# Attention phases of a five-phase graph network: the pair loop skewed by one graph, wider score and copy instructions, and elementwise work put on GpSimd

### What does this kernel compute?

```python
# L0: masked attention, 12 heads of 32
scores = einsum(q, k) / sqrt(32) + beta * adj
scores = where(adj > 0, scores, -9e15)
x = layernorm(x + softmax(scores) @ v)
x = layernorm(x + two_graph_convolutions(x, adj))              # L1
# L2: biased attention, 12 heads, output projection
scores = einsum(q, k) * 384 ** -0.5 + (adj + adj)
p = softmax(scores), zero where all scores of a row are 0
x = layernorm(x + (p @ v) @ Wo.T + bo)
x = layernorm(x + graph_convolution(x, adj))                   # L3
```

### Which lines change?

In both attention phases:

- the scores of graph 0 of the next pair, their first maxima and exponentials move into the step of this pair, ahead of the v projections; the input rows are transposed a step earlier, behind the transposes of graph 1, and `x` is loaded three pairs ahead;
- the four score banks are one tensor, and `take_scores`, `max_scores`, `copy_probT` and `copy_probT_rest` each work on two banks in one instruction; VectorE copies half of the transposed probabilities of both graphs;
- GpSimd computes the mask (in L0), adds `x` (in L0), scales all probabilities (in L2) and normalises both graphs in one go, a subtraction and a multiplication over 128x768.

```diff
 # TensorE, attention: one step
-   transpose_rows(ph, i + 1, o, ...)
-   weigh_values(I - 1, R0 - 2, o, 1)
-   scores(I, s, 0)
-   mix_heads(I - 1, 1)
-   opening_qk(J, 0, q_in_psum, ...)
-   scores(I, s, 1)
-   opening_qk(J, 1, k_in_psum, ...)
-   transpose_prob(I, 0)
-   opening_v(J, 0)
-   opening_v(J, 1)
-   weigh_values(I, R0, s, 0)
-   transpose_prob(I, 1)
-   mix_heads(I, 0)
+   scores(I, s, 1, i)
+   opening_q(J, 0)
+   mix_heads(I - 1, 1)
+   opening_q(J, 1)
+   transpose_prob(I, 0, False)
+   opening_k(J, 0)
+   opening_k(J, 1)
+   weigh_values(I, R0, s, 0, is_first(i))
+   scores(J, o, 0, i + 1)
+   opening_v(J, 0)
+   opening_v(J, 1)
+   transpose_prob(I, 1, not opening)
+   opening_rows(i + 2, J + 1, s)
+   mix_heads(I, 0)
+   weigh_values(I, R0, s, 1, False)
 # ScalarE, attention
+                    exps(I, 0, (2,))
+                    copy_att(I - 1, 1)
+                    exps(I, 0, (3,))
+                    exps(I, 1, (0,))
+                    opening_q(J, o, 0)
+                    exps(I, 1, (1,))
+                    opening_q(J, o, 1)
+                    copy_probT(I, 0)
+                    exps(I, 1, (2, 3))
+                    opening_k(J, o, 0)
+                    opening_k(J, o, 1)
+                    copy_att(I, 0)
+                    exps(J, 0, (0, 1))
+                    copy_probT(I, 1)
 # VectorE, attention
+                    opening_xT(J, 0)
+                    opening_xT(J, 1)
+                    unmix(i - 1, I - 1, o, 0)
+                    gate_rows(i, I, 0)
+                    take_scores(I, s, 1, 0)
+                    att_low(I - 1, 1)
+                    max_scores(I, 1, 0)
+                    take_scores(I, s, 1, 1)
+                    softmax_rcp(i, I, 0, 1)
+                    max_scores(I, 1, 1)
+                    unmix(i - 1, I - 1, o, 1)
+                    gate_rows(i, I, 1)
+                    softmax_rcp(i, I, 1, 0)
+                    copy_probT_rest(I, 0)
+                    row_stats, row_mean of pair i - 1, both graphs
+                    opening_k(J, o, 0)
+                    opening_k(J, o, 1)
+                    softmax_rcp(i, I, 1, 1)
+                    att_low(I, 0)
+                    take_scores(J, o, 0, 0)
+                    max_scores(J, 0, 0)
+                    take_scores(J, o, 0, 1)
+                    opening_v(J, o, 0)
+                    max_scores(J, 0, 1)
+                    opening_v(J, o, 1)
+                    softmax_rcp(i + 1, J, 0, 0)
+                    copy_probT_rest(I, 1)
 # VectorE: scores of two banks at once
-                        score[g][:, r], SCORE_BANKS[r][:, 0:D].rearrange("p (m q) -> p m q", m=C),
+                        score[g][:, rs, :, :].rearrange("p r m q -> p (r m) q"), score_psum[:, rs, 0:D],
 # GpSimd, attention: one step
+                    scale_prob(i, I, 0, 0)
+                    scale_prob(i, I, 0, 1)
+                    opening(i + 1, J, o)
+                    add_bo(i, s)
+                    add_x(ph, i - 1, o)
+                    scale_prob(i, I, 1, 0)
+                    scale_prob(i, I, 1, 1)
+                    normalise(ph, i - 1)
 # GpSimd: normalisation of a pair
+                nc.gpsimd.tensor_tensor(y_pair[:, :, :], y_pair[:, :, :], y_mv_pair[:, :, 0:1].to_broadcast([128, 2, D]),
+                                        ALU.subtract).then_inc(y_centred, 1)
+                nc.gpsimd.tensor_tensor(y_out_pair[:, :, :], y_pair[:, :, :], y_rstd_pair[:, :].unsqueeze(2).to_broadcast([128, 2, D]),
+                                        ALU.mult).then_inc(result_ready, 2)
```

More of the change, by code:

```diff
@@ L102, in build @@
         adj_in = [sb(f"adj_in{s}", [128, 2, N]) for s in range(2)]
-        y = [sb(f"y{g}", [128, D]) for g in range(2)]
+        y_pair = sb("y", [128, 2, D])
         y_stats = [sb(f"y_stats{g}", [128, 6]) for g in range(2)]
[L105 to L108, removed]
+        y_mv_pair = sb("y_mv", [128, 2, 2])
+        y_var_pair = sb("y_var", [128, 2])
+        y_rstd_pair = sb("y_rstd", [128, 2])
+        y_out_pair = sb("y_out", [128, 2, D])
+        y = [y_pair[:, g, :] for g in range(2)]
+        y_mv = [y_mv_pair[:, g, :] for g in range(2)]
+        y_var = [y_var_pair[:, g:g + 1] for g in range(2)]
+        y_rstd = [y_rstd_pair[:, g:g + 1] for g in range(2)]
+        y_out = [y_out_pair[:, g, :] for g in range(2)]
         xT_hi = sb("xT_hi", [128, C, G2], FP32R)
@@ L163, in build @@
         c_rs = [sb(f"c_rs{g}", [128, 3]) for g in range(2)]
-        bank = [ctx.enter_context(nc.psum_tensor(f"bank{n}", [128, 512], FP32)) for n in range(8)]
+        score_psum = ctx.enter_context(nc.psum_tensor("score_psum", [128, 4, 512], FP32))
+        bank = [score_psum[:, n, :] for n in range(4)]
+        bank += [ctx.enter_context(nc.psum_tensor(f"bank{n}", [128, 512], FP32)) for n in range(4, 8)]
         SCORE_BANKS = bank[0:4]
@@ L305, in _ @@
             load_x(PHASES[0], 1, 1)
+            load_adj(PHASES[0], 1, 1)
             for ph in PHASES:
+                ahead = 3 if ph["kind"] == "attention" else 2
                 if ph["r"] is not None:
                     load_res(ph, 0, 0)
+                if ahead == 3:
+                    load_x(ph, 2, 0)
                 def step(i, s):
[L311 to L315, removed]
+                    if not isinstance(i, int) or i + ahead < PAIRS:
+                        load_x(ph, i + ahead, (s + ahead) % 2)
+                    elif i + ahead - PAIRS < 2 and ph["p"] + 1 < len(PHASES):
+                        load_x(PHASES[ph["p"] + 1], i + ahead - PAIRS, (s + ahead) % 2)
+                    if not isinstance(i, int) or i + 2 < PAIRS:
+                        load_adj(ph, i + 2, s)
+                    elif ph["p"] + 1 < len(PHASES):
+                        load_adj(PHASES[ph["p"] + 1], i + 2 - PAIRS, s)
                     if is_first(i):
@@ L323, in step @@
                         load_res(ph, i + 1, 1 - s)
-                run_pairs(sp, step)
+                step(0, 0)
+                step(1, 1)
+                with sp.Fori(1, PAIRS // 2 - 2) as half:
+                    step(2 * half, 0)
+                    step(2 * half + 1, 1)
+                for i in range(PAIRS - 4, PAIRS):
+                    step(i, i % 2)
                 for g in range(2):
@@ L379, in wide, with opening_half, opening_q, opening_k @@
                     return last
[L381 to L387, removed]
+                def opening_half(weight, half, in_psum):
+                    for n, m in enumerate(((0, 1), (2,))[half]):
+                        last = wide(PROJ_BANKS[half][:, n * G2:(n + 1) * G2], weight, m)
+                    last.then_inc(in_psum, 1)
+                def opening_q(J, half):
+                    if half == 0:
+                        pe.wait_ge(xT_hi_ready, 2 * J + 2)
+                        pe.wait_ge(xT_lo_ready, 2 * J + 2)
+                    opening_half(0, half, q_in_psum)
+                def opening_k(J, half):
+                    pe.wait_ge(q_ready, 2 * J + half + 1)
+                    opening_half(1, half, k_in_psum)
                 def opening_v(J, g):
-                    hold(pe, k_ready, 2 * J + 1 + g)
                     steps = [(a, b, c) for c in range(C) for a, b in (("hi", "hi"), ("hi", "lo"), ("lo", "hi"))]
@@ L395, in opening_v, with scores @@
                     last.then_inc(v_in_psum, 1)
-                def scores(I, s, g, first=False):
+                def scores(I, s, g, at):
                     n = 2 * I + g
[L401 to L404, removed]
+                    if g == 0:
+                        pe.wait_ge(k_ready, 2 * I + 2)
+                    if is_first(at) and g == 0:
+                        if before:
+                            pe.wait_ge(self_ready, 2 * PAIRS * (before["k"] + 1))
+                    elif is_first(at):
+                        pe.wait_ge(scores_ready, 2 * n)
+                    else:
+                        pe.wait_ge(probT_ready, n - 1)
+                        pe.wait_ge(probT_rest_ready, n - 1)
                     for m in range(C):
@@ L424, in transpose_prob @@
                             pe.wait_ge(exp_ready, R * n + r + 1)
[L425 to L432, removed]
+                        elif r % 2 == 0:
+                            pe.wait_ge(prob_ready, 2 * (n - 2 * PAIRS * k) + r // 2 + 1)
+                        if r % 2 == 0:
+                            if closing:
+                                pe.wait_ge((probT_ready, probT_rest_ready)[r // 2], n)
+                            else:
+                                pe.wait_ge(scores_ready, 2 * (n + 1) + r // 2 + 1)
                         for m in range(C):
@@ L470, in mix_heads, with opening_rows, prologue, step @@
                     last.then_inc(mixed_in_psum, 1)
-                def step(i, s, main=True):
+                def opening_rows(j, J, s):
+                    transpose_rows(ph, j, s, PROJ_BANKS, [[(v_ready, 2 * J - 1)], [(v_ready, 2 * J)]])
```

(151 more changed lines are left out.)

255 lines of the change are left out of this document (87 added, 168 removed).

### What did one profiled run look like?

How to read it: one execution, slowest core, us unless ns; L and a number is a source line. 1 busy time by engine, 2 the same in 40 slices (tenths; PEclk the granted TensorE clock), 3 DMA queues, 4 the chain that set the end, 5 groups by cost and what they waited for, 6 DMA issues and landing times.

```text
span 2791.7 us, 73929 instructions
## 1 busy us (share of the span) xinstructions
PE 2633.5 (94%) x21504; PEld 2420.4 (87%) x21504; DVE 2479.8 (89%) x6384; ACT 1581.3 (57%) x5457; POOL 1247.4 (45%) x1931
## 2 busy tenths in 40 slices
PE   7999999989999999999999999999999989999998
PEld 6888888879999999888888888888888879888887
DVE  6888888897777778999999899899989989999999
ACT  5877877875444445333333477677766763333333
POOL 0000000005555555666666544444434446666665
PEclk9999999999999999999999999999999999999999
DMA  3222222123222113222222311121112112222222
GB/s 121 68 75 65 66 75 68 63 76 102 66 66 64 62 65 112 88 82 94 75 94 80 120 52 57 60 68 59 56 56 69 63 66 74 85 94 75 94 79 68
DMA packets 177939, 210.98 MB, mean 76 GB/s; under 512 B 13776, under 2 KB 177872, under 8 KB 177872
## 3 DMA queue, kind: packets, MB, share of 16 engines
q1 hardware_dynamic: 177872, 210.16, 23.6%
HBM read 147.20 MB, written 62.91 MB: 75 GB/s over the span
## 4 chain that ended last, share of the span: by engine, by line
PE 49%; DVE 21%; issue 16%; ACT 12%; DVEq 1%; POOL 0%; DMA 0%; ACTq 0%; SPq 0%; POOLq 0%
PE bank L547 21%; ACT prob L659 8%; PE bank L377 4%; PE bank L434 4%; PE bank L575 4%; PE bank L393 4%; DVE score L869 3%; PE bank L529 3%; DVE neg_max L877 2%; PE bank L468 2%; PE bank L342 2%; PE bank L565 2%; DVE prob L1058 1%; PE bank L566 1%; PE bank L452 1%
## 5 line engine op out<-in xcount | busy, mean ns | idle before, releaser
L659 ACT ACTIVATE prob<-score,neg_max 128x128 f32<-128x128 f32 x1536 | 597.2, 395 | 221.1 <-DVE neg_max L877 217.6
L547 PE MATMUL bank<-w_hi,xT_hi 128*128 128x384 f32 x1728 | 601.6, 348 | 0.7 <-issue 0.7
L547 PE MATMUL bank<-w_lo,xT_hi 128*128 128x384 f32 x1728 | 584.9, 339 | 0.0
L547 PE MATMUL bank<-w_hi,xT_lo 128*128 128x384 f32 x1728 | 584.7, 338 | 0.0
L1236 POOL TENSOR_TENSOR y_var<-y_mv,ln_eps 128x1 f32<-128x1 f32 x256 | 55.3, 216 | 825.3 <-DVE y_mv L813 818.1
L377 PE MATMUL bank<-xT_hi,w_hi 128*128 128x256 f32 x1152 | 334.6, 290 | 53.9 <-DVE xT_lo L830 39.1
L1333 POOL TENSOR_TENSOR side_lo<-score,side_hi 128x384 fp32r<-128x384 f32 x192 | 201.8, 1051 | 305.5 <-ACT side_hi L750 305.5
L547 PEld LDWEIGHTS bank<-w_hi,xT_hi 128*128 128x128 f32 x1728 | 324.4, 188 | 0.9 <-issue 0.9
L547 PEld LDWEIGHTS bank<-w_lo,xT_hi 128*128 128x128 f32 x1728 | 324.9, 188 | 0.0
L377 PE MATMUL bank<-xT_lo,w_hi 128*128 128x256 f32 x1152 | 324.5, 282 | 0.0
L377 PE MATMUL bank<-xT_hi,w_lo 128*128 128x256 f32 x1152 | 324.4, 282 | 0.0
(11 more groups left out here) (109 smaller groups left out, 6614.3 us busy)
## 6 DMA issues: line engine op xcount, KB each, us to landing
between<-y_out SPq DMA_DIRECT2D x256, 192.0 KB, 1.9
x_in<-between SPq DMA_DIRECT2D x128, 384.0 KB, 3.9
x_res<-between SPq DMA_DIRECT2D x96, 384.0 KB, 3.4
adj_in<-in_adj SPq DMA_DIRECT2D x160, 128.0 KB, 3.4
x_in<-in_x SPq DMA_DIRECT2D x32, 384.0 KB, 4.0
x_res<-in_x SPq DMA_DIRECT2D x32, 384.0 KB, 3.4
out_dram<-y_out SPq DMA_DIRECT2D x64, 192.0 KB, 1.9
w_raw<-in_L_gnn_Wq SPq DMA_DIRECT2D x2, 576.0 KB, 6.2
```

What stands on the lines that cost most here:

```text
L547: last = nc.tensor.matmul(dst, xT[a][:, c, g * N:(g + 1) * N], w[b][:, weight, c, :], start=x == 0, stop=x == len(steps) - 1)
L659: last = nc.scalar.activation(prob[g][:, r, m, :], score[g][:, r, m, :], ACT.Exp, bias=neg_max[g][:, hd:hd + 1], accum_out=p_sum[g][:, hd: ...
```

### How fast was the old version?

| | |
|---|---|
| time, median of 3 (lowest, highest) | 2793.24 us (2792.87, 2793.99) |
| span of the profiled execution | 2791.7 us |
| busy: PE, PEld, DVE | 2633.5 (94%), 2420.4 (87%), 2479.8 (89%) |
| busy: ACT, POOL | 1581.3 (57%), 1247.4 (45%) |
| chain that ended last | PE 49%, DVE 21%, issue 16%, ACT 12% |

### What happened to the run time?

Run time went down by 2.4%.

The changed kernel takes 2726.68 us (median) against 2793.05 us before, a ratio of 0.9758 (95% interval 0.9745 to 0.9771). It is 66.4 us faster. The ratio is that of the fast executions: one of the four of the changed kernel took 4700.33 us at a granted clock of 0.83, against 0.99 in the other three.

What follows compares the result with a forecast made beforehand. TensorE was taken to bound both attention phases, so only its waits could be won. From 2793 us, 35 us came off for L0 and 16 for L2, and 2 were added for starts and ends: 2744 us, between 2718 and 2780.

Steps and rivals of the forecast that it cites:

- TensorE bounds both phases, and only its waits can be won: L0 and L2: TensorE's work stays as it is; its waits are 1.34 us a pair in L0, 1.2 in L2.
- Both waits of L0 go: L0: earlier row transposes cover the chain over xT_hi and xT_lo; q is read out while TensorE works.
- VectorE no longer trails: L0: VectorE, busy 391 of 440 us, loses about 3 us a pair to GpSimd and wider instructions.
- The wide probability copy as a cost of L0: L0: small new waits expected for the wide probability copy ahead of the second weighing, leaving 1.1 us a pair gained.
- L0's term: L0: 1.1 us a pair gained, 35 us in all, out of waits of 1.34 us a pair.
- L2's term: L2: a pair takes about 20.8 us, 0.5 us under the kernel before, 16 us gained in all.
- The trip round VectorE, GpSimd, TensorE and VectorE: L2: followed round one pair, through reciprocal, GpSimd scaling and transposes, these engines make about 20.8 us.
- The 2 us lost at starts and ends: Starts and ends of phases: perhaps 2 us added, since GpSimd's normalisation of 128x768 comes last.
- The other side: L2 round trip costs 1.5 us a pair more, L0's win falls to 0.5 us: about 2825 us; slower 0.08.

### Why was the prediction right in its direction and range, and short by a quarter of the win?

**The main cause.** The forecast was 2744 us, between 2718 and 2780 us, and the changed kernel takes 2726.7 us: 49 us were forecast and 66 measured. The 66 us come from the two attention phases, 34.6 us in L0 and 32.7 us in L2, and each phase has a cause of its own. In L0 it is the new order, helped by the two-bank instructions. L0 took 642.2 us before and 617.5 us with the order alone (one-bank instructions, elementwise work on VectorE), 607.2 us with order and wide instructions but the elementwise work left on VectorE, and 607.6 us with the full change. With the old order and the rest of the change it took 628.8 us. GpSimd's share of the work is worth nothing to the length of L0 once the order is new. In L2 the order won only together with the normalisation on GpSimd. With order and wide instructions, but the normalisation on VectorE, L2 took 750.0 us, 39 us more than the 710.6 us before, and with the normalisation on GpSimd 677.9 us. With everything but the order L2 took 747.5 us, and 734.4 us with the last quarter of the probabilities scaled on VectorE as before. The normalisation sat where VectorE's time goes straight into the pair, 2.28 us longer for 2.40 us put in. Its own work is the small part of that: its two instructions on VectorE take 0.87 us in L0, and in L2 0.84 us of waiting was there to be filled. The rest is 1.22 us of waiting for a factor from GpSimd and 1.15 us that they last longer beside GpSimd's scaling. So it is shown that the normalisation had to leave this place, and not that it had to leave VectorE.

**TensorE bounds both phases, and only its waits can be won.** Right for the larger part. TensorE was busy for 93% of a window in L0 and 94% in L2 and is busy for 98% of both now. Of the 67.3 us that the two phases gave, 51.8 us are less idle time of TensorE. The other 15.5 us are busy time that nearly the same matmuls no longer take, which the prediction put at nothing and no run explains.

**Both waits of L0 go.** Right, for reasons that the runs divide. The wait ahead of q was VectorE's lateness with xT_lo. It was 0.87 us a pair, and it went as well when the old order was kept and VectorE relieved by the rest of the change. The new order removes it too, with VectorE fully loaded: either is enough. The wait ahead of k, for the read-out of q, was one of order. In the old order with the rest of the change it grew from 0.47 to 1.0 us a pair, in the new order it is gone. A new one of 0.29 us a pair has come, ahead of the scores and for the read-out of k.

**"VectorE no longer trails", as a reason in L0.** Hardly needed. In the new order, with the elementwise work on VectorE, it is busy for 287 of 300 us and the phase takes the same 607 us. TensorE waits for it there for 0.39 us a pair, and the steady pair is 0.13 us longer.

**The wide probability copy as a cost of L0.** The prediction had the wide copy as a small new wait ahead of the second weighing. That wait did not come: in 300 us of L0 TensorE idles for 0.6 us in all ahead of its weighings. As a whole the wide instructions win. Splitting all of them again made L0 13.4 us and L2 16.1 us longer; the copy was not split by itself. A wide take needs 0.953 us where two one-bank takes in a row need 1.01 us, and the maxima save as much; that these savings follow one another in the chain from scores to copies is an inference. By the Trainium skill, page "VectorE: DVE Perf Modes", section on the TRN2 errata, an addition of two fp32 tensors takes (N+151)/0.96 ns: an estimate of 957 ns for 768 elements and of 557 for 384. The trace agrees within 2% (953 and 550 ns), though these takes read PSUM.

**L0's term, 1.1 us a pair and 35 us.** The phase gave 34.6 us, but the match is luck, by two errors that cancel. A pair gave 1.27 us, from 18.99 to 17.72 (40.6 us over 32), and 6.0 us were lost at the start and the end of the phase.

**L2's term, 0.5 us a pair and 16 us.** This is the term that was mis-sized. The trip round VectorE, GpSimd, TensorE and VectorE was put at 20.8 us, and the pair takes 20.69. That does not confirm the trip: its parts were not set down, and TensorE, busy for 98% of the phase's window, leaves it no more than 0.4 us a pair. What it was subtracted from was wrong. Counting whole pairs in a window of 300 us gave 21.4 us for the pair before, and the distance between 25 equal instructions gives 21.67. The 0.6 us that was left was then written as 0.5. The pair gained 0.98 us, 31.4 us over 32 pairs, twice the forecast.

**The 2 us lost at starts and ends.** Measured are 6.0 us lost in L0 and 1.3 us won in L2, so 4.7 us lost, plus 1.6 us in the rest of the kernel.

**The other side, a round trip 1.5 us longer than before in L2.** It did not come in the changed kernel, but it was close by. With the normalisation on VectorE the pair of L2 took 22.97 us, 1.3 us longer than before, and the whole kernel 2793.75 us, with nothing left of the win.

What stays open: how much of L2's loss in the old order, or with the work on VectorE, belongs to the parts and how much to the positions that I gave the returned instructions. Other positions were not run, above all a normalisation on VectorE away from GpSimd's scaling, with the factor computed long before.

### What carries over to other kernels?

An in-order engine that is busy for 96% of the time can be nearly harmless (VectorE in L0), and one busy for 91% can set the pace (VectorE in L2, both with the elementwise work on it): what counts is whether its work lies between an arrival that ends a wait and the hand-over that starts the next one. It is worth trying to move work out of that stretch before moving it off the engine; no run here did so. A new order of work and a new share of work can each lose alone and win together, so a phase that loses under one is no proof against it. And take the time of a loop from the distance between equal instructions far apart, never from a count in a window: here 0.27 us a pair, 8.6 us over 32, were missing from a term of 16.

### What did the hardware show that was not expected?

A tiny VectorE instruction can last as long as GpSimd's. In L2 the gate, a TENSOR_SCALAR of 128x12, took 172 to 175 ns before. In the changed kernel one of the two in each pair lasts about 1.09 us, and the longest 1.65 us:

```profile
L930 DVE TENSOR_SCALAR p_gate<-abs_max x64: 172/176/1647, 1566.9 to 2218.2; 128x12 f32<-128x12 f32 x64
```

One of the long ones starts at 1803.65 and lasts until the 1.85 us bias addition on GpSimd, started at 1802.86, has ended (VectorE first, then GpSimd):

```profile
1803.65 1.09 DVE L930 TENSOR_SCALAR p_gate<-abs_max 128x12 f32<-128x12 f32 x1
```

```profile
1802.86 1.85 POOL L1309 TENSOR_TENSOR x_res<-x_res,vec 128x768 f32<-128x768 f32 x1
```

Likewise y_out, a TENSOR_SCALAR of 128x384, with the normalisation on VectorE: two of them took 0.87 us together in L0, 0.47 us each. In L2 the first starts at 1806.06 us, GpSimd's scaling at 1806.17, and the two take 2.02 us together (0.48 us the shortest, 1.63 us the longest). That scaling took 1.70 instead of 1.47 us:

```profile
1806.17 1.70 POOL L1332 TENSOR_TENSOR prob<-prob,p_scale 128x768 f32<-128x768 f32 x1
```

The takes and maxima keep their 0.95 us in L2, beside GpSimd or not. The Trainium skill, page "SBUF — State Buffer", section "SBUF: two separate sides", describes an exclusive lock on a port pair that GpSimd shares with VectorE for some of VectorE's instructions, which the one that starts first holds for its whole instruction. Both cases agree with it. That 1.15 of the 2.02 us of the normalisation in L2 come with GpSimd's scaling beside it is what the trace shows; that a lock is the reason is the page's account.
